# Last message pass of a two-layer graph network: online softmax in chunks of 16 pairs instead of a separate score stage; first division and norm moved into the shared feed-forward block

## The chip, the cores and the metric

One core of one Trainium2 chip runs the whole program. The metric is the device time of one execution in microseconds. The kernel before took 3726.47 us (median of three runs, 3723.8 to 3730.51 us). Its profiled execution took 3732.52 us, with a span of 3730.7 us from the first to the last instruction.

## The reference

A graph of 3125 nodes with 256 features, 50,000 edges sorted by destination, and an edge type of 8.

```
xn = norm(x)
x  = x + typed_attention(xn) + linear_attention(xn)      # layer 0: 8 heads of 32, softmax over incoming edges
xf = norm(x)
x  = x + gelu(xf W1s + b1s) W2s + b2s + routed(xf)       # shared block of width 1024; top 2 of 8 experts
xn = norm(x)
h1 = relu(gcn(xn))                                       # with self loops
hw = h1 W2
e  = leaky_relu(hw.att_src [src] + hw.att_dst [dst], 0.2)   # one score for each edge, and for each self loop
m  = segment_max(e, dst);  ex = exp(e - m[dst]);  s = segment_sum(ex, dst)
g  = relu(segment_sum(ex/s[dst] * hw[src], dst) + b2)    # the last message pass
x  = x + g + mix(xn)                                     # mix: linear attention, then an MLP of width 768
x  = x + the tokens that a score selects, through an MLP of width 1024
```

The change touches the part from `e` to `segment_sum` (the last message pass), and the step from the end of layer 0's message pass (its division by the softmax sum, the residual, `norm`) to the shared block.

## The kernel before

Nodes lie in 25 tiles of 128 (`NT`). Edges lie in 196 blocks of 256 (`NB`), and each block is cut by the destination tiles it holds edges for, which gives 220 pairs of block and tile (`G`). `find_groups` (L388) works these out on the chip, and leaves index rows in SBUF (`e.blk`, `e.tile`, `e.upto`) that the engines read into registers. It also writes two tables to HBM: `local_row` (each pair's destinations within the tile) and `low_row` (each block's sources, lower seven bits).

A message pass does for each pair: weigh the 256 gathered rows by their softmax weights (VectorE, the `msg` tile), multiply them by a one-hot matrix of the destinations that ScalarE makes (TensorE), and add the result into the tile's sum (VectorE). The rows come from an HBM table by indirect DMA, two for each block, issued by GpSimd into a ring of buffers. SyncE counts blocks as landed (`ready`) and hands buffers back (`freed`) once VectorE has weighed all pairs of a block.

All instructions are issued in the order written out in Python. Each stage (`with stage(...)`) is closed by a barrier of all engines. Code is mostly straight-line, so the 220 pairs are 220 copies of the same few instructions.

**Layer 0** (`attend`, L1255) works the softmax out online. The 220 pairs are in 14 chunks of 16 (`CHUNKS`). The source scores are columns of the gathered rows; ScalarE copies them out 22 pairs ahead (`fetch`, L1415). In seven steps, placed at the six pairs before a chunk starts (`LEAD`), the four engines transpose the chunk's scores, scan for the running maximum of each destination, carry it over from the chunk before, take the exponential and transpose the weights back. What is already in the tile's sum is scaled by `fade` when the maximum rises (L1549). The ring has 28 buffers. After it comes the stage `finish_attention0` (L1590), the stage of `layer_norm` (L186), and then `route_and_share` (L1645), in which the router's logits for all tiles come first, then per five tiles (a chunk of 640 tokens) eight up-products, Gelu, and five down-products. The routing ends in 50 indirect DMAs that scatter the tokens to the experts' rows (L1833), queued on GpSimd as soon as `slots` is known.

**The last pass** has three parts in one stage. `score2` (L2177) finds both scores of each edge by one-hot products: 49 units for the sources (256 KB of `low_row` broadcast to all partitions, one comparison, 24 products, a mask, a product with it and a reduction) and 44 units for the destinations (320 KB of `local_row`, one comparison, 10 products, one reduction). `segment_softmax` (L935) does the whole softmax at once over a [98, 2, 256] layout. `aggregate` (L1065) runs the 220 pairs, with the MLP of `mix` riding along (`MlpRide`, L1179: 78 up-products with Gelu on ScalarE, 25 down-products, spread over the pairs). The gathers start with the stage, into a ring of 20 buffers, and wait there until the softmax is done. Gathers read rows of 256 floats from `rows2`.

Of the kernel before, what the change touches and what calls it, by code (L numbers as in the profile page):

```python
# [13 lines left out]
P = 128  # L14
# [342 lines left out]
class Edges:  # L357
# [3 lines left out]
    def __init__(self, m):  # L361
        self.local = m.sb("e_local", [P, K2, G])
        self.select = m.sb("e_select", [P, 2, NB])
        self.step = m.sb("e_step", [BH, 2, BLK])
        self.back = m.sb("e_back", [BH, 2, BLK])
        self.first = m.sb("e_first", [BH, 2, BLK])
        self.last = m.sb("e_last", [BH, 2, BLK])
        self.cont = m.sb("e_cont", [H0, NB])
        self.over_prev = m.sb("e_over_prev", [H0, NB])
        self.over_this = m.sb("e_over_this", [H0, NB])  # L370
# [5 lines left out]
    def paired(self, m):  # L376
# [11 lines left out]
def find_groups(nc, c, a, e, packed, local_row, low_row):  # L388


    with Mem(nc) as m, stage(nc, "zeroed", "loaded", "iotas", "packed", "stored", "counted", "chain", "fetched", "totalled",
                             "block_made", "block_turned", "block_kept", "low_made", "pairs_made", "pairs_turned",
                             "local_made", "turned", "ends_made", "ends_turned", "ends_kept", "local_cast", "rows_out",
                             "runs_made", "runs_turned", "runs_kept") as (
            block, zeroed, loaded, iotas, packed_up, stored, counted, chain, fetched, totalled,
            block_made, block_turned, block_kept, low_made, pairs_made, pairs_turned,
            local_made, turned, ends_made, ends_turned, ends_kept, local_cast, rows_out,
# [6 lines left out]
        lowi = m.sb("g_lowi", [BH, 2, BLK], I32)  # L404
        low = m.sb("g_low", [BH, 2, BLK], BF16)
# [31 lines left out]
        edge = m.sb("g_edge", [BH, 2, BLK])  # L437
        runs = m.sb("g_runs", [BH, 2])
        rep = m.sb("g_rep", [BH, 2, 3, H0])
        rows = m.sb("g_rows", [H0, 3, NB])  # L440
        same = m.sb("g_same", [H0, NB])
        prev = m.sb("g_prev", [H0, NB])
        this = m.sb("g_this", [H0, NB])
# [8 lines left out]
        trow = m.ps("g_trow", [P, 3, 512])  # L452

        @block.sync
        def _(sp):
# [11 lines left out]
            sp.wait_ge(low_made, 1)  # L467
            for h in range(2):
                sp.dma_start(low_row[h * BH:(h + 1) * BH], low[:, h, :]).then_inc(rows_out, 16)
# [3 lines left out]
            sp.wait_ge(rows_out, 64)  # L473
# [12 lines left out]
        def _(pe):  # L486
# [16 lines left out]
            pe.wait_ge(ends_made, 1)  # L503
            for q in range(3):
# [418 lines left out]
def score_target0(nc, sc, target):  # L923


    with Mem(nc) as m, stage(nc, "chain") as (block, chain):
# [8 lines left out]
def segment_softmax(nc, tag, c, e, heads, channels, s, source, out, banks, source_made, s_made, banks_free):  # L935

# [2194 lines left out]
```

## Time and profile before

| what | value |
|---|---|
| profiled execution | 3732.52 us, span 3730.7 us |
| PE / DVE / ACT / POOL busy | 69% / 38% / 28% / 37% |
| granted TensorE clock, mean | 0.813 |
| layer 0 message pass (`attend`) | 439 to 1151 us |
| division, residual, norm, logits | 1152 to 1220 us |
| shared feed-forward block | 1220 to 1450 us |
| last pass: scores | 2694 to 2852 us |
| last pass: softmax | 2852 to 2881 us |
| last pass: 220 pairs | 2881 to 3483 us |

The times are microseconds from the first instruction. A granted clock of 1.00 is 2.4 GHz, 0.50 is 1.2 GHz. PE is TensorE, PEld its weight loads, DVE VectorE, ACT ScalarE, POOL GpSimd; a name with a q at its end is the engine's sequencer. An instruction's idle time stands in brackets with what ended it; "issue" is waiting that nothing in the profile explains.

### The profile page before, as it was taken

The page shows a single profiled execution, that of the slowest core. Times are in us where ns is not written, and L with a number is a line of the kernel's source. Part 1 is how long each engine was busy: PE and PEld are TensorE (multiplying, and loading weights), DVE is VectorE, ACT ScalarE, POOL GpSimd, SP SyncE. Part 2 cuts the span into 40 slices and gives each one's busy share as a digit, 9 for nine tenths or more (in the row PEclk, how much of TensorE's full clock was granted, in tenths as well). Part 3 has the DMA queues.
Part 4 walks back from the last instruction along what each step waited for, and adds up shares of the span by engine and source line. Part 5 has one row for each costly group of instructions (what it writes and reads, how often), then busy time and mean ns, then how long its engine had stood idle before and what let it go on. Part 6 is the DMA issues. An engine that isn't in the chain of part 4 may idle for free. (4 is left out here: it accounts for less than half of the span.)

```text
span 3730.7 us, 44933 instructions
## 1 busy us (share of the span) xinstructions
PE 2577.2 (69%) x12282; PEld 1921.9 (52%) x12282; DVE 1415.3 (38%) x3375; ACT 1062.6 (28%) x2733; POOL 1368.2 (37%) x1383
## 2 busy tenths in 40 slices
PE   2599626666655778999974577675635667676697
PEld 2465314444434657888863344453434555555575
DVE  4655224544556200000014111222547344444767
ACT  1022213333343111322322243334301333333321
POOL 1022356665640310000013666666230666565110
PEclk7599857777886889999986788787755888888899
DMA  4045433332320102565643333333264222222101
GB/s 161 19 150 184 145 82 93 90 90 81 91 64 25 51 20 84 187 196 179 193 135 103 112 91 91 89 90 92 72 188 142 85 82 84 78 84 78 60 1 35
DMA packets 241044, 370.74 MB, mean 99 GB/s; under 512 B 65140, under 2 KB 171073, under 8 KB 240836
## 3 DMA queue, kind: packets, MB, share of 16 engines
q0 software_dynamic: 63632, 179.42, 16.5%
q1 hardware_dynamic: 147694, 157.81, 13.4%
q10 hardware_dynamic: 29510, 31.06, 2.4%
q8 instruction: 92, 1.51, 0.2%
q14 instruction: 116, 0.95, 0.1%
HBM read 306.56 MB, written 61.61 MB: 99 GB/s over the span
## 5 line engine op out<-in xcount | busy, mean ns | idle before, releaser
L1089 POOL DMA_INDIRECT ag_rows<-rows,e_bsrc x392 | 387.7, 989 | 399.5 <-SPq L1100 257.0
L1307 POOL DMA_INDIRECT at_rows<-values,e_brow x392 | 396.9, 1013 | 282.8 <-SPq L1318 142.1
L2458 POOL DMA_INDIRECT cm_rows<-rows,e_bsrc x392 | 371.0, 946 | 227.7 <-issue 104.9
L1383 PE MATMUL at_part<-at_msg,x 128*128 128x265 f32 x880 | 308.0, 500 | 184.9 <-DVE at_msg L1538 114.7
L1114 PE MATMUL banks<-ag_msg,ag_one 128*128 128x258 f32 x880 | 262.6, 439 | 194.4 <-DVE ag_msg L1146 139.6
L1383 PEld LDWEIGHTS at_part<-at_msg,x 128*128 128x128 f32 x880 | 200.0, 245 | 271.0 <-issue 123.9
L1114 PEld LDWEIGHTS banks<-ag_msg,ag_one 128*128 128x128 f32 x880 | 185.9, 219 | 253.3 <-DVE ag_msg L1146 123.6
L2538 PE MATMUL cm_part<-cm_rows,cm_one 128*128 x880 | 260.3, 444 | 58.3 <-issue 35.1
L1979 POOL DMA_INDIRECT je_y<-expert_out,slots x50 | 48.4, 968 | 648.0 <-POOLq L75 613.9
L2660 DVE TENSOR_TENSOR h<-h,cm_part 128x256 f32 x220 | 92.3, 420 | 461.7 <-PE cm_part L2538 210.0
L2538 PEld LDWEIGHTS cm_part<-cm_rows,cm_one 128*128 128x128 f32 x880 | 184.9, 222 | 122.3 <-issue 96.3
L1905 PE MATMUL x_up<-x_xt,x_w 128*128 128x256 f32 x1024 | 229.4, 383 | 6.1 <-DMA x_b<-in_L_ffn_b2p 6.1
L1916 PE MATMUL x_down<-x_w,x_hid 128*128 128x256 f32 x1024 | 229.6, 382 | 4.5 <-ACT x_hid L1935 0.6
L1935 ACT ACTIVATE x_hid<-x_up,x_b 128x256 f32<-128x256 f32 x256 | 121.2, 473 | 332.0 <-PE x_up L1905 332.0
L1905 PEld LDWEIGHTS x_up<-x_xt,x_w 128*128 128x128 f32 x1024 | 196.6, 192 | 33.8 <-issue 6.5
L1916 PEld LDWEIGHTS x_down<-x_w,x_hid 128*128 128x128 f32 x1024 | 191.9, 190 | 37.0 <-ACT x_hid L1935 12.2
L1956 DVE TENSOR_TENSOR x_y<-x_down,x_b 128x256 f32<-128x256 f32 x64 | 27.2, 425 | 456.8 <-PE x_down L1916 456.8
L2549 ACT ACTIVATE cm_one<-iota,e_local 128x128 f32<-128x128 f32 x440 | 133.2, 388 | 233.5 <-DMA expert_in<-xn,slots 109.2
L1393 ACT ACTIVATE x<-iota,e_local 128x128 f32<-128x128 f32 x440 | 133.3, 387 | 186.5 <-DMA p_brow<-local_row 91.8
L830 PE MATMUL p_ring<-cat,xnt 128*128 128x512 f32 x400 | 183.5, 601 | 0.4 <-DVE p_vals L887 0.4
L1124 ACT ACTIVATE ag_one<-iota,e_local 128x128 f32<-128x128 f32 x440 | 133.3, 387 | 167.6 <-PE banks L1114 90.9
L1538 DVE TENSOR_TENSOR at_msg<-at_rows,at_w 128x528 f32<-128x528 f32 x220 | 155.2, 706 | 38.3 <-issue 24.1
(602 smaller groups left out, 4264.3 us busy)
## 6 DMA issues: line engine op xcount, KB each, us to landing
x_w<-in_L_ffn_W1p SPq DMA_DIRECT2D x32, 1024.0 KB
x_w<-in_L_ffn_W2p SPq DMA_DIRECT2D x32, 1024.0 KB
values<-p_hv ACTq DMA_DIRECT2D x25, 1088.0 KB
p_brow<-local_row SPq DMA_DIRECT2D x44, 320.0 KB, 3.6
xn_acc<-local_row SPq DMA_DIRECT2D x44, 320.0 KB
xn_acc<-low_row SPq DMA_DIRECT2D x49, 256.0 KB
expert_in<-z_z POOLq DMA_DIRECT2D x8, 1024.0 KB
x_xr<-expert_in SPq DMA_DIRECT2D x32, 256.0 KB, 2.7
```

The source lines that it names most:

```text
L830: last = pe.matmul(ring[:, b, :], xnt[:, k, t * P:(t + 1) * P], cat[:, k, b * 512:(b + 1) * 512], start=(k == 0), stop=(k == DC - 1))
L1089: pool.indirect_dma_start(rows[:, b % slots, k, :], None, table, bass.IndirectOffsetOnAxis(index[:, k, b:b + 1], 0)).then_inc(gathered[b % ...
L1114: last = pe.matmul(part[:, n % deep, 0:wide], one[:, j % 2, k, u, :], msg[:, n % 4, k, :], start=(k == 0), stop=(k == K2 - 1))
L1124: last = act.activation(one[:, j % 2, k, u, :], c.iota[:], ACT.Abs, bias=e.local[:, k, j * U + u:j * U + u + 1], scale=-1.0)
L1307: pool.indirect_dma_start(rows[:, b % RING, k, :], None, table, bass.IndirectOffsetOnAxis(e.block_row[:, k, b:b + 1], 0)).then_inc(gathere ...
L1383: last = pe.matmul(part[:, n % deep, 0:wide], one[:, n // U % 2, k, n % U, :], msg[:, n % 4, k, :], start=(k == 0), stop=(k == K2 - 1))
L1393: last = act.activation(one[:, j % 2, k, u, :], c.iota[:], ACT.Abs, bias=e.local[:, k, j * U + u:j * U + u + 1], scale=-1.0)
L1538: dve.tensor_tensor(msg[:, n % 4, :, 0:VW].rearrange("p k (h w) -> p k h w", w=HW), row.rearrange("p k (h w) -> p k h w", w=HW), w[:, pc % ...
L1905: last = pe.matmul(up_ps[:, f % 3, 0:GM], w1[:, b, k, f * P:(f + 1) * P], xt[:, b, k, :], start=(k == 0), stop=(k == DC - 1))
L1916: last = pe.matmul(down_ps[:, j, 0:D], hid[:, f, j * P:(j + 1) * P], w2[:, b, f, :], start=(f == 0), stop=(f == fb - 1))
L2458: pool.indirect_dma_start(rows[:, b % SLOTS, k, :], None, table, bass.IndirectOffsetOnAxis(e.block_src[:, k, b:b + 1], 0)).then_inc(gather ...
L2538: last = pe.matmul(part[:, n % deep, :], one[:, n // U % 2, k, u, :], rows[:, bass.ds(at[u] % SLOTS, 1), k, :].squeeze(1), start=(k == 0), ...
```

## The change

`score2`, `segment_softmax`, `aggregate` and `finish_attention0` go, and with them `low_row` and what `find_groups` prepared for them. `rows2` gets a 257th column, the source score. `attend_last` takes their place, modelled on `attend`, with one head, a ring of 28, and the MLP riding along; the destinations' scores are matched at its start, before any chunk.

```diff
-                sp.dma_start(table[lo * P:(lo + U) * P]..., out[:, lo:lo + U, 0:D])
+                sp.dma_start(table[lo * P:(lo + U) * P]..., out[:, lo:lo + U, 0:D + 1])
...
+def attend_last(nc, c, e, target, local_row, table, acc, ride):
+        @block.gpsimd                        # 196 blocks, two gathers each, ring of 28
+            for b in range(NB):
+                if b >= RING:
+                    pool.wait_ge(freed, b - RING + 1)
+                for k in range(K2):
+                    pool.indirect_dma_start(rows[:, b % RING, k, :], None, table, ...)
+        @block.tensor
+            def match(v):                    # 44 units before the pairs
+                at = several(nc, mybir.EngineType.PE, e.tile, v * U, U, NT)
+                pe.wait_ge(matcher, v + 1)
...
+                for n, tile in enumerate(at):
+                    for k in range(K2):
+                        last = pe.matmul(hits[:, v % 2, k, n, :], onet[:, v % 2, cut], target[:, tile]..., start=True, stop=True)
+            def softmax(pc, lo, m, i):
+                if i == 0:                   # waits for the copied scores and all 44 matched units
+                    pe.wait_ge(copied, lo + m)
+                    pe.wait_ge(target_kept, UNITS)
...                                         # six products of 128 columns
+            for v in range(UNITS):
+                match(v)
+            for n in range(-LEAD, G):
+                if n in step_of:
+                    softmax(*step_of[n])
+                if n < 0:
+                    continue
+                ride.multiply(pe, n)
...                                         # the pair's two products, as before
+        @block.scalar
+            for n in range(FREE - LEAD):
+                fetch(n)
+            for n in range(-LEAD, G):
+                if n == -LEAD + 1:
+                    hots(0)
+                if n >= 0 and n % U == 0 and n + U < G:
+                    hots(n // U + 1)
+                if n + FREE < G:
+                    fetch(n + FREE)
+                if n in step_of:
+                    softmax(*step_of[n])     # i = 3: Exp of the chunk's scores; i = 6: Exp of fade
+                if n >= 0:
+                    ride.shape(act, n)       # Gelu
+        @block.vector
+            dve.memset(acc, 0.0).then_inc(cleared, 1)
+            prepare(0)
+            for v in range(UNITS):
+                if v + 1 < UNITS:
+                    prepare(v + 1)
+                keep(v)
...
+            for n in range(-LEAD, G + 2):    # softmax steps, weigh(n), ride.add(n), add_up(n - 2)
```

The down-products of the riding MLP use one PSUM bank instead of two. In `route_and_share`, VectorE now divides, adds the residual and normalises five tiles at a time; the root is taken on GpSimd, TensorE turns the tiles between the products, and the logits come in the third chunk:

```diff
+            def prepare(g):                  # five tiles: divide, add, statistics, normalise
+                dve.tensor_tensor(v, v, den[:, of, :]..., ALU.mult).then_inc(divided, 1)
...
+                mo.variance(dve, link, g * U, U, varied)
+                dve.wait_ge(rooted, g + 1)
+                mo.refine(dve, link, g * U, U)
...
+            for g in range(3):
+                prepare(g)
+            dve.wait_ge(loaded, 16 * len(loads))
+            for t in range(2):
+                add(t)
+            prepare(3)
+            for t in range(2, U):
+                add(t)
+            prepare(4)
+            for t in range(U, 2 * U):
+                add(t)
...
+    turn_at = {2 + t: t for t in range(U, NT)}   # steps between the products
+    route_at = NT + 2                            # the logits, at step 27 of 65
+    PLACED = 2 * U                               # placement after the down-product of tile 10, was tile 2
```

`find_groups` loses 8 instructions of `low`, `edge` and `rep`, and the block from L642 to L660 (`e.step`, `e.back`, `e.first`, `e.last`, `e.cont` and the like). `gcn_to_gat` loses the split of the source score into three bf16 parts.

## Rows read from the trace of the kernel before

**Rows 1.** The page, busy time and share of the span of each engine.
```profile
PE 2577.2 (69%) x12282; PEld 1921.9 (52%) x12282; DVE 1415.3 (38%) x3375; ACT 1062.6 (28%) x2733; POOL 1368.2 (37%) x1383
```
**Rows 2.** Windows: length; PE, PEld, DVE, ACT, POOL busy (records); clock, DMA share, GB/s.
```profile
523.00:1093.00 570.00, 345.77 (x1133) 230.89 (x1132) 275.62 (x669) 206.53 (x656) 342.64 (x335) 0.76 0.32 88
1093.00:1151.00 58.00, 46.06 (x162) 30.98 (x160) 40.71 (x97) 24.81 (x70) 1.30 (x2) 0.82 0.02 6
2881.00:3446.00 565.00, 375.46 (x1355) 295.96 (x1356) 234.56 (x639) 205.06 (x503) 348.96 (x352) 0.82 0.28 82
```
**Rows 3.** The same windows, only the weighing instruction (L1538, L1538, L1146) of VectorE.
```profile
523.00:1093.00 570.00, 133.32 (x189) 0.76 0.32 88
1093.00:1151.00 58.00, 21.84 (x31) 0.82 0.02 6
2881.00:3446.00 565.00, 137.51 (x199) 0.82 0.28 82
```
**Rows 4.** Timeline, start of the last pass: start, duration, engine, line, operation, [idle before <-releaser].
```profile
2694.88 1.00 POOL L1089 DMA_INDIRECT ag_rows<-rows,e_bsrc  x1 [35.80 <-POOLq L60]
...
2744.20 0.18 PE L2229 MATMUL banks<-own,xn_acc 128*128 128x25 bf16 x1 [2.62 <-issue]
...
2744.27 0.95 POOL L1089 DMA_INDIRECT ag_rows<-rows,e_bsrc  x1 [0.31 <-issue]
...
2751.25 0.36 DVE L2285 TENSOR_TENSOR q_mask<-q_mask,banks 128x200 f32<-128x200 f32 x1 [35.60 <-remote]
...
2880.94 0.69 DVE L1146 TENSOR_TENSOR ag_msg<-ag_rows,scores 128x512 f32 x1
```
**Rows 5.** Windows, the matching units of the last pass without gathers.
```profile
2752.00:2852.00 100.00, 64.78 (x1528) 59.66 (x1529) 84.33 (x270) 0.00 (x0) 0.00 (x0) 0.50 0.77 240
```
**Rows 6.** Timeline, layer 0's first chunk: its scores on TensorE, its first weighed message.
```profile
507.09 1.22 PE L1331 MATMUL at_turn<-ident,at_src 128*128 128x128 f32 x4 [73.98 <-ACT at_src L1415]
...
523.38 1.95 DVE L1538 TENSOR_TENSOR at_msg<-at_rows,at_w 128x528 f32<-128x528 f32 x3 [0.99 <-ACT at_w L1431]
```
**Rows 7.** One line each: the riding MLP's down-products and its table load.
```profile
L1220 PE MATMUL banks<-ff_w,mr_hid x300: 377/379/797, 2931.4 to 3471.2; 128*128 128x256 f32 x150
...
L1232 ACT ACT_TABLE_LOAD  x1: 1283/1283/1283, 2893.1 to 2893.1; - x1
```
**Rows 8.** Timeline, from the end of layer 0's pass to the shared block.
```profile
1152.28 0.18 DVE L1599 COPY degree<-acc 128x25 f32<-128x25 f32 x1 [1.17 <-PEq L75]
...
1161.21 6.89 DVE L1609 TENSOR_TENSOR x<-xnt,acc 128x3200 f32<-128x3200 f32 x2
...
1198.72 21.47 PE L1687 MATMUL r_ps<-wr,xnt 128*128 128x8 f32 x100 [2.88 <-PEq L60]
...
1220.05 15.37 PE L1696 MATMUL ff_up<-xnt,ff_w 128*128 128x320 f32 x49
```
**Rows 9.** Timeline, last block: five tiles' statistics, turned tiles, first up-product.
```profile
3495.18 1.73 DVE L2879 BATCH_NORM_STATS2 fi_st<-x 128x6 f32<-128x256 f32 x5
...
3500.61 0.69 PE L2753 MATMUL fi_turn<-ident,fi_slot 128*128 128x128 f32 x2 [17.70 <-DVE fi_slot L2890]
...
3507.00 11.14 PE L2783 MATMUL fi_up<-xnt,fi_w 128*128 128x320 f32 x32 [0.61 <-ACT xnt L2802]
```
**Rows 10.** Windows, shared block: its second chunk, and the third to fifth.
```profile
1258.40:1341.00 82.60, 39.99 (x146) 30.70 (x145) 6.07 (x18) 6.34 (x8) 48.56 (x50) 0.71 0.22 80
1341.00:1450.00 109.00, 104.38 (x433) 81.58 (x431) 11.78 (x31) 19.04 (x24) 0.00 (x0) 1.00 0.00 1
```
**Rows 11.** Timeline, VectorE's first instruction after the scatter in the second chunk.
```profile
1327.37 0.42 DVE L1748 TENSOR_TENSOR x<-x,ff_down 128x256 f32<-128x256 f32 x1 [65.76 <-DMA w<-in_L_gnn_W]
```
**Rows 12.** Timeline of `find_groups`: removed block's start, what the next part waits for, its start.
```profile
110.90 0.42 DVE L642 TENSOR_SCALAR g_edge<-g_edge 98x512 f32<-98x512 f32 x1
...
112.86 0.33 ACT L545 COPY g_runrows<-g_turn 1x220 f32<-1x220 f32 x1
...
117.98 0.24 DVE L662 MEMSET e_same<- 1x220 f32 x1
```

More of the change, by code:

```diff
@@ new lines, in _ @@
+        @block.sync
+        def _(sp):
+            units = local_row.rearrange("(b g) e -> b (g e)", g=U)
+            for v in range(UNITS):
+                if v >= 3:
+                    sp.wait_ge(matcher, v - 2)
+                sp.dma_start(brow[:, v % 3, :], units[v:v + 1].broadcast_to([P, BT * P])).then_inc(row_in[v % 3], 16)
+            for b in range(NB):
+                sp.wait_ge(gathered[b % RING], 16 * K2 * (b // RING + 1))
+                sp.sem_inc(ready, 1)
+                if FREE <= b < NB - RING + FREE:
+                    pairs = sp.value_load(e.upto[0:1, b - FREE:b - FREE + 1], min_val=1, max_val=G)
+                    sp.wait_ge(weighted, pairs)
+                    sp.sem_inc(freed, 1)
@@ new lines, in _ @@
+            dve.memset(acc, 0.0).then_inc(cleared, 1)
+            prepare(0)
+            for v in range(UNITS):
+                if v + 1 < UNITS:
+                    prepare(v + 1)
+                keep(v)
+            dve.wait_ge(cleared, 1)
+            blks, tiles = [], []
+            for n in range(-LEAD, G + 2):
+                if n in step_of:
+                    softmax(*step_of[n])
+                if 0 <= n < G:
+                    if n % U == 0:
+                        blks = several(nc, mybir.EngineType.DVE, e.blk, n, U, NB - 1)
+                    weigh(n, blks[n % U])
+                    ride.add(dve, n)
+                if n >= 2:
+                    if (n - 2) % U == 0:
+                        tiles = several(nc, mybir.EngineType.DVE, e.tile, n - 2, U, NT)
+                    add_up(n - 2, tiles[(n - 2) % U])
@@ L1714, in _, with keep, beside @@
         def _(act):
-            act.wait_ge(lowered, 1)
-            act.activation(logits[:], logits[:], ACT.Exp).then_inc(exped, 1)
+            def keep(t):
+                act.wait_ge(turned, t + 1)
+                for k in range(DC):
+                    last = act.copy(xnt[:, k, t * P:(t + 1) * P], turn[:, k * P:(k + 1) * P])
+                last.then_inc(kept, 1)
+            def beside(s):
+                if s in turn_at:
+                    keep(turn_at[s])
+                if s == route_at + 2:
+                    act.wait_ge(lowered, 1)
+                    act.activation(logits[:], logits[:], ACT.Exp).then_inc(exped, 1)
+            for t in range(U):
+                keep(t)
+            act.wait_ge(loaded, 16 * len(loads))
             for j in range(NT // U):
@@ L1808, in _ @@
             dve.tensor_scalar(expert[:], gid[:], float(NX - 1), None, ALU.min)
-            for t in range(3, NT):
+            for t in range(PLACED + 1, NT):
                 add(t)
@@ L3016, in program @@
             e.typed(m0)
-            e.paired(m0)
             g = m0.sb("g0", [P, DC, D])
```

818 lines of the change are left out of this document (341 added, 477 removed).

## The prediction

> **What bounds the kernel now.** I read the page's busy times first [rows 1]: no engine is busy over 69% of the span, so the question is for each stage what its order of work waits for. The stages' windows come next [rows 2]. In both message passes GpSimd is the busiest sequencer: its gathers take 0.95 us with 0.30 us between them [rows 4], 1.25 us from start to start. Layer 0's pass has 335 of them in 570 us, 419 us of streaming, and 151 us in which GpSimd is held back; the last pass has 352 in 565 us, 440 and 125 us [rows 2]. VectorE weighs 189 pairs in the first window and 199 in the last [rows 3]: 3.02 and 2.84 us a pair. Once the gathers are through, layer 0's pass takes 58 us for 31 pairs, 1.87 us each [rows 2, 3], with the same work per pair. So the pairs are not bound by their arithmetic.
>
> The timeline shows by what [rows 4]. While the first 40 gathers stream, from 2694.9 to 2745.2, TensorE issues its small products one by one, up to 2.6 us apart, with "issue" before each; VectorE sits idle for 35.6 us and goes on at 2751.25, some 6 us after the last gather. The shared block shows it again: its chunk with the 50 scatters takes 82.6 us, the three after it 109 us, 36.3 each, and VectorE is idle for 65.8 us until after the scatter [rows 10, 11]. I read it thus: while GpSimd streams indirect DMAs, straight-line code reaches the other engines late, and it catches up when GpSimd pauses. The page's instruction queues, which are DMA queues too, fit that; no row proves it.
>
> Here the Trainium skill speaks against my reading (Runtime: NRT & Kernel Launch, Instruction fetch mechanics): each sequencer fetches its next block of code while it executes the present one, so that fetching is mostly hidden. The trace disagrees with "hidden" wherever indirect DMAs stream; were the rule right here, rival 3 below would hold.
>
> **`find_groups`.** The eight instructions of `low`, `edge` and `rep` lie beside the fetch of `got`, and give nothing: its landing is late next. The block from L642 to L660 runs from 110.90 to 117.98; what follows it waits for the run rows, copied by 113.2 (112.86 + 0.33) [rows 12]. Gain 4.7 us; bounds 3 and 7.
>
> **Division, norm, logits.** Now from 1152.28 to the first up-product at 1220.05, 67.8 us [rows 8]. After the change one group of five tiles must be ready. Degree, sum and reciprocal stay, 2.1 us to 1154.4. The division of all 25 tiles then runs to 1161.2, and the two additions take 6.9 us [rows 8]; a fifth of both is 2.8 us. From the statistics to the first turned tile is 5.4 us in the last block, which has this very order with the root on GpSimd, and 6.4 us more to the first up-product [rows 9]. Sum: 1154.4 + 2.8 + 5.4 + 6.4 = 1169. The weights' load, started at 1152 instead of 1169, lies beside it. That is 51 us sooner. It is paid back in part inside the block:
> - the logits, 21.5 us for 100 records on a half-speed clock [rows 8], some 11 us at full clock, between products;
> - 20 tiles to turn: 0.66 us each on a half clock by the last block's rows (0.69 for the first) [rows 9], 0.4 at full clock, 8 us;
> - the first chunk starts on a half clock: 32 records in 11.1 us there [rows 9] against 49 in 15.4 at 1220 [rows 8]. I take 6 us for the chunk;
> - `add(2)` stands behind `prepare(3)`, about 10 us by the sum above: the fifth down-product waits some 3 us, and TensorE behind it;
> - Exp among the Gelus: two table loads of 1.3 us [rows 7].
>
> Together 31 us, so a gain of 20. The scatter moves from the second chunk to the fourth and costs the same 82.6 - 36.3 = 46 us there; it fits, since about 70 us of products follow it. Bounds: 5 (the turned tiles stall products as well) and 35 (turns and logits hidden under the products' waits).
>
> **Last pass, until the first message.** Now 2694.9 to 2880.9, 186 us [rows 4]. `gcn_to_gat` ends 1 us sooner. The ring of 28 lets 56 gathers stream, 70 us, to 2764; with the same 5 to 6 us of catching up TensorE is free at 2769. By then it may have issued what it issues now, some 90 records, of which register loads take a part: 6 of 44 units. Each of the other 38 broadcasts 128 x 1280 bf16, 328 KB. At the 240 GB/s of the window in which 576 KB a unit of both kinds move [rows 5] that is 1.36 us, at best 1.2; VectorE's share falls (0.55 + 0.22 us of 1.9). 38 x 1.25 = 47 us, to 2816. The first chunk takes 16.3 us from its scores to the first message in layer 0 [rows 6], and one table load of 1.3 us more: 2834, 47 us sooner than now. The 16 fetches and 5.7 us of clearing are hidden under the gathers. Bounds 2815 and 2850.
>
> **Last pass, the pairs.** No row has Gelu riding and the chunks' softmax together. Streaming costs 336 x 1.25 = 419 us again for 189 pairs. The held-back time I scale by how many instructions must come through, for which records stand: layer 0 has 1133 + 669 + 656 = 2458 in its window for 151 us, 61 ns each; the last pass 1355 + 639 + 503 = 2497 for 125 us, 50 ns each [rows 2]. The new pass, from layer 0's: TensorE loses the mix products (150 records in 220 pairs) and gains the MLP (300 down [rows 7] and 312 up), and its scores need 12 records where scores and masks took 10 to 12: 1550. VectorE gains the weight column's copy for each pair and 50 additions for 25: 880. ScalarE gains 67 Gelus and the table loads: Exp comes twice for each of 14 chunks, and by the due lists a Gelu lies between nearly all, 54 changes of table where there are 2, 48 of them in the window: 770. Sum 3200 x 50 to 61 ns = 160 to 195, I take 178. 419 + 178 = 597 us for 189 pairs, 3.16 a pair. The last 31 pairs: 58 us [rows 2] and a few us of the MLP, 62. So 659 us against 602 now, ending at 2834 + 659 = 3493, against 3483. The pass loses 10 us: what the front gives is taken back by slower pairs. Bounds: 580 us (no more held back than now) and 740 (below). The down bank used singly costs nothing: products of one tile are due two pairs after those of the other. The 257th column adds 4 bytes to 1024; 1088-byte rows stream at the same 1.25 us.
>
> **Sum.** -4.7 - 20 + 10 = -15 us on the profiled 3732.5, so 3717.5. The median lies 6 us under the profiled time: 3711.
>
> **Rivals.**
> 1. *The tables* (slower). ScalarE issues in order: behind each load wait the fetches, the one-hots and the slopes that VectorE waits for. If all 54 loads of 1.28 us [rows 7] lie on the path, 69 us: 3780. For: ScalarE feeds both TensorE and VectorE in each chunk. Against: it is busy 36% of layer 0's window [rows 2]. From about 23 us on, a third of them, the change is slower. The same time comes out if TensorE's idle time per pair in layer 0 (224 us in 189 pairs, 1.19) stays and the MLP's work adds: 346 us, plus some 0.23 us each for 530 records, less 30 for the mix, plus 224: 662 for 189 pairs. The Trainium skill (ScalarE: Activation LUTs, What ACT_TABLE_LOAD costs) puts 2.66 us on each change, as the engine also drains. By it the 54 changes would be 144 us and the time 3855. The rows here show 1.28 for the load and no drain by itself.
> 2. *The pairs keep today's pace.* The held-back time is set by waits that overlap, not by records: 189 pairs in 570 as in layer 0, tail 58, ending at 2834 + 628 = 3462, 31 us sooner than forecast: 3680. For: layer 0 and the last pass differ in work and little in time. Against: the tail, at 1.87 us, shows that neither is floored by gathers (2.2 us a pair).
> 3. *Late code is no cost of the gathers.* Then matching starts at once: 44 x 1.25 = 55 us, done at 2755, first message at 2772, 62 us before the forecast's 2834: 3650. Rows 4 and 10 speak against it.
> 4. *The shared block gains nothing*, since turns and logits take all back: 3731, no change.
>
> **Chances.** Forecast 0.48 (its own range 3690 to 3735), rival 1 in whole or in part 0.29, rival 2 0.15, rival 3 0.03, rival 4 0.05. A difference of 0.2%, 7.5 us, can be told from none. Of the forecast's 0.48, 0.33 lies under 3719, 0.09 within the band and 0.06 over it. Faster 0.33 + 0.15 + 0.03 = 0.51, same 0.09 + 0.03 + 0.03 = 0.15, slower 0.34. Range 3672 to 3775: rival 2 within its lower end, rival 1 nearly whole within its upper.
>
> **What would show it.** The first up-product of the shared block at about 1165 (5 us sooner by `find_groups`), the scatter's chunk the fourth and 46 us longer than the others. In the last pass: TensorE crawling until the 56th gather, the first message 140 us after the pass's start, 3.1 to 3.2 us a pair while gathers go, under 2.3 after. If ScalarE is busy over half of the pass and VectorE waits longest for it, rival 1 holds. If matching runs at full pace beside the gathers, my reading of the stalls is wrong, and with it the largest term.

## The result: slower by 0.75%, and the profile after

The kernel before took 3723.83 us in the median of 7 runs, the changed one 3749.57 (3743.44 to 3768.7, 7 runs): ratio 1.0075, 95% interval 1.0054 to 1.0096, 26 us slower where I forecast 13 faster. The profiled execution of the changed kernel took 3744.88 us with a span of 3743.1 us, 12.4 longer than before's. The other 13 of the 26 lie between the profiled runs and the medians: this one is 5 us under its kernel's median, that of before 9 over its own.

The page's busy times of the changed kernel, against [rows 1]:

```profile
PE 2592.5 (69%) x11392; PEld 1908.8 (51%) x11392; DVE 1416.3 (38%) x3494; ACT 1161.7 (31%) x3025; POOL 1385.7 (37%) x1389
```

ScalarE has 99 us more, the riding MLP's table loads among them. By the traces, from each stage's first to its last instruction, the 12.4 us come out so: everything up to the end of layer 0's pass -4.6; from there to the first expert 311.6 to 298.5, -13.1; from there to the last pass's first gather -3.0; the last pass until its first message 186.0 to 161.3, -24.7; its pairs 600.1 to 657.5, +57.4; the rest +0.4.

Timeline of the shared block, its first turned tile and first up-product, against [rows 8]:

```profile
1158.25 0.69 PE L1704 MATMUL r_turn<-ident,xn 128*128 128x128 f32 x2 [12.44 <-DVE xn L1827]
...
1164.65 15.74 PE L1730 MATMUL ff_up<-xnt,ff_w 128*128 128x320 f32 x49 [0.61 <-ACT xnt L1754]
```

That is the 1165 of the forecast. From it to the first expert's product the block now takes 277.8 us where it took 240.1: 37.7 are paid back. The logits took most of what this is over the forecast's 31:

```profile
1253.18 17.50 PE L1715 MATMUL r_ps<-r_wr,xnt 128*128 128x8 f32 x100
```

They were put at 11 us for a full clock; the clock granted in this stretch was 0.62. The scatter's chunk is the fourth, 1309.1 to 1393.4, about 48 us longer than the last (46 forecast).

Windows of the last pass (columns as in [rows 2]): the first 56 gathers, the stall behind them, the rest of the matching, the first chunk's softmax, then the pairs with gathers and without.

```profile
2674.20:2747.00 72.80, 5.88 (x80) 5.06 (x80) 10.89 (x15) 0.00 (x0) 55.95 (x56) 0.50 0.52 150
2747.00:2753.00 6.00, 0.00 (x0) 0.00 (x0) 0.04 (x1) 0.00 (x0) 0.00 (x0) 0.50 0.08 23
2753.00:2822.00 69.00, 26.55 (x360) 22.78 (x360) 24.81 (x73) 2.92 (x15) 0.00 (x0) 0.50 0.48 158
2822.00:2835.50 13.50, 4.36 (x25) 2.81 (x24) 5.70 (x24) 7.53 (x21) 0.00 (x0) 0.63 0.00 1
...
2835.50:3426.00 590.50, 402.59 (x1573) 300.48 (x1573) 286.84 (x874) 290.62 (x767) 343.72 (x335) 0.84 0.28 76
3426.00:3493.50 67.50, 54.59 (x228) 41.97 (x228) 44.08 (x133) 38.67 (x89) 0.94 (x1) 0.85 0.02 5
```

80 TensorE records are 8 of 44 units while gathers stream (6 forecast); VectorE is free at 2753, 79 us after the start. The other 36 units take 69 us, 1.92 each. The timeline inside the first window shows what the stall now looks like:

```profile
2703.26 0.22 DVE L1502 TENSOR_REDUCE al_dst<-al_part 128x20 f32<-128x60 f32 x1 [10.55 <-DMA cm_rows<-rows,e_bsrc]
2703.40 0.56 DVE L1498 TENSOR_SCALAR al_one<-al_msg,part 128x1280 bf16<-128x1280 bf16 x1
2704.09 0.71 PE L1366 MATMUL al_part<-target,al_one 128*128 x10 [10.53 <-DVE al_one L1498]
2728.46 0.22 DVE L1502 TENSOR_REDUCE al_dst<-al_part 128x20 f32<-128x60 f32 x1 [24.51 <-DMA cm_rows<-rows,e_bsrc]
...
2752.96 0.22 DVE L1502 TENSOR_REDUCE al_dst<-al_part 128x20 f32<-128x60 f32 x1 [23.82 <-DMA cm_rows<-rows,e_bsrc]
```

The reduction needs only a unit's products, and those of its unit were done before 2704.8. It starts at 2728.46. The releaser named is a DMA of an earlier stage, which says only that no recorded event of this one released it. In [rows 4] TensorE was the engine that crawled; here it is VectorE, and TensorE waits for its one-hots.

The first chunk's scores come behind a wait that the forecast had hidden:

```profile
2813.50 1.07 ACT L1450 COPY al_src<-al_rows 128x2 f32 x5 [146.69 <-SPq L1350]
2824.19 1.03 PE L1379 MATMUL al_turn<-ident,al_src 128*16 128x128 f32 x4 [2.18 <-ACT al_src L1450]
```

ScalarE's fetches wait until SyncE counts landed blocks. SyncE does so only behind its 44 row loads, the last of which it issues at 2812.9, so the 16 fetches are not hidden under the gathers. Here they cost 2 us, since the last unit is kept at 2822.2.

### The profile page after: what moved, and what is told of

Same layout as the page of the kernel before. It is cut to its first block and busy times, and to the rows that moved or that the text cites. A ratio compares the mean times of both kernels' runs of the same rounds, so it can differ in the third digit from the quotient of the medians.

```text
span 3743.1 us, 43166 instructions
## 1 busy us (share of the span) xinstructions
PE 2592.5 (69%) x11392; PEld 1908.8 (51%) x11392; DVE 1416.3 (38%) x3494; ACT 1161.7 (31%) x3025; POOL 1385.7 (37%) x1389
## 3 DMA queue, kind: packets, MB, share of 16 engines
q1 hardware_dynamic: 140414, 144.87, 12.4%
## 5 line engine op out<-in xcount | busy, mean ns | idle before, releaser
L1338 POOL DMA_INDIRECT al_rows<-rows,e_bsrc x392 | 400.6, 1022 | 389.1 <-SPq L1354 239.4
L1420 PE MATMUL al_part<-al_msg,al_one 128*128 128x258 f32 x880 | 256.9, 430 | 92.3 <-DVE al_msg L1574 61.2
L1420 PEld LDWEIGHTS al_part<-al_msg,al_one 128*128 128x128 f32 x880 | 180.6, 214 | 137.5 <-DVE al_msg L1574 61.4
L1432 ACT ACTIVATE al_one<-iota,e_local 128x128 f32<-128x128 f32 x440 | 133.2, 388 | 123.3 <-PE al_part L1420 75.3
```

The costliest lines, as they stand in the source:

```text
L1338: pool.indirect_dma_start(rows[:, b % RING, k, :], None, table, bass.IndirectOffsetOnAxis(e.block_src[:, k, b:b + 1], 0)).then_inc(gathere ...
L1420: last = pe.matmul(part[:, n % deep, 0:wide], one[:, n // U % 2, k, n % U, :], msg[:, n % 4, k, :], start=(k == 0), stop=(k == K2 - 1))
L1432: last = act.activation(one[:, j % 2, k, u, :], c.iota[:], ACT.Abs, bias=e.local[:, k, j * U + u:j * U + u + 1], scale=-1.0)
```

## The experiments

The kernel before ran beside each of them, in five sessions, with medians of 3748.1, 3742.6, 3715.7, 3718.4 and 3739.7 us, so only ratios are compared across sessions. Of the profiles I compare two lengths: front (first gather to first message; 186.0 before, 161.3 after) and pairs (first to last message; 600.1 and 657.5). In the five kernels of the first three sessions whose last pass has all gathers and every step of the changed kernel's loop (one with Relu for Gelu), the pairs took 672 to 679 us: the profile of the changed kernel was a short one. slope_dve, with the changed kernel's ratio, had 653.1 in the fourth session, so single profiles of this loop scatter by some 20 us. The old loop's lie at 600.1, 600.9 and 600.9.

### One part alone

block_only has the old last pass and the new shared block, pass_only the reverse:

```
 # block_only: the kernel before, with
-finish_attention0(nc, acc0, xnt, x, degree)
-layer_norm(nc, "ln1_", c, x, xnt, xn)
-route_and_share(nc, c, xnt, x, xn, wr, weights, best, ...)
+route_and_share(nc, c, acc0, degree, xnt, x, xn, ..., weights, loads, best, ...)
 # pass_only: the changed kernel, with the lines of "-" for that of "+"
```

> The kernel before with the shared block's part of the change alone: division, norm, turns and logits inside the shared feed-forward block; find_groups and the last pass stay as before. Theory A (the whole loss lies in the last pass): first up-product of the shared block at about 1169, 51 us sooner; the experts begin 13 us sooner (1447 for 1460) and the rest follows unchanged: span 3716 to 3719, time 3710 in the median, ratio 0.996 to 0.997. Theory B (the gain of the block is given back behind it, since later stages wait for something else): the experts begin sooner but the span stays within 3 us of 3730.7, ratio 0.999 to 1.001.

> The changed kernel with the division, norm and shared block of before: only find_groups and the last pass are changed. Theory A (the whole loss lies in the last pass): find_groups gives 4.7 us, the pass from its first gather to the last weighed pair takes 821 us where it took 789: the span is 3730.7 - 4.7 + 32 = 3757, ratio 1.007 to 1.011. Theory B (the pass's loss comes with the block's change, by another placing in memory or of code): the pass takes under 805 us here and the ratio is under 1.004.

block_only: ratio 0.9955 (0.9937 to 0.9973), 17 us faster; first up-product 20.8 us after the end of layer 0's pass, where it was 71.5; 299.4 us from there to the first expert (before 311.6); last pass 186.4 and 600.9 as before. pass_only: 1.0117 (1.009 to 1.0143), 44 us slower; front 162.9, pairs 674.1. The two sum to 27 us, the changed kernel's 26. So the whole loss lies in the last pass. The pass alone costs 49 us (44 and the 4.7 of `find_groups`), dearer than theory A's 32 us by the 17 us that its pairs are longer than in the profile I took the 32 from.

### Tables

```
-            attend_last(..., MlpRide(xnt, x, ACT.Gelu, weights))
+            attend_last(..., MlpRide(xnt, x, ACT.Relu, weights))
```

> The changed kernel with Relu for Gelu in the MLP that rides in the last pass (leaves Gelu out): the riding function no longer takes ScalarE's table from Exp, so 54 table loads of 1.28 us fall to 2 or so. Theory R (records: what is held back goes by the number of instructions): 52 fewer of 3200, 3 us, at most 10 us shorter; the pairs stay at 3.05 to 3.15 us while the gathers go. Theory T (tables on the path): VectorE waited 90 us for al_slope on ScalarE in the pass of the changed kernel, and the loads stand ahead of it; 23 to 69 us shorter, ratio 0.988 to 1.001 against the kernel before.

Windows of the pairs while gathers go, pass_only and then ride_relu:

```profile
2866.00:3474.00 608.00, 409.47 (x1570) 304.33 (x1570) 287.29 (x874) 291.44 (x767) 339.90 (x336) 0.82 0.28 74
```

```profile
2850.70:3466.00 615.30, 409.91 (x1573) 304.21 (x1574) 286.80 (x875) 231.51 (x722) 338.93 (x335) 0.81 0.27 73
```

ScalarE is 60 us less busy and the pairs take 677.8 us, not fewer; ratio 1.0087 (1.0056 to 1.0119). The tables cost nothing that can be measured, and by the two intervals not more than some 10 us: rival 1, which needed 23, has fallen. That ScalarE had idle time to put the loads in fits this and was not tested. The forecast's sign for rival 1 had half come: ScalarE was busy 49% of the window, and VectorE did wait longest for it. By the 2.66 us for each change in the Trainium skill (ScalarE: Activation LUTs, What ACT_TABLE_LOAD costs) some 140 us would have come off, and the run disagrees with that as a price for the pass.

### What holds the others back while gathers stream

hold delays the gathers. hw_all and soft_plain replace them by plain copies of as many rows and bytes, with fixed rows in order for the scattered ones, the first from other queues and the second from GpSimd:

```
 # hold, in GpSimd's loop over blocks
+                if b == 1:
+                    pool.wait_ge(target_kept, UNITS)
 # hw_all: GpSimd's gathers go; ScalarE's queue (28 blocks) and SyncE's (the rest)
+                act.dma_start(rows[:, b % RING, k, :], table[(b % NT) * P:(b % NT + 1) * P])...
+                sp.dma_start(rows[:, to % RING, k, :], table[(to % NT) * P:(to % NT + 1) * P])...
 # soft_plain, on GpSimd
-                    pool.indirect_dma_start(rows[:, b % RING, k, :], None, table, ...)
+                    pool.dma_start(rows[:, b % RING, k, :], table[(b % NT) * P:(b % NT + 1) * P])...
```

> The changed kernel with GpSimd waiting, after block 0 of the last pass, until all 44 matching units are kept. Theory C (late code while GpSimd streams indirect DMAs): matching runs at its own pace of 1.4 to 2.05 us a unit from the start and is done 80 to 90 us after the pass's start (now 148), with no idle stretch of VectorE over 3 us in it; then 28 gathers must come, 35 us, before the first chunk's scores, so the first message comes 135 to 170 us after the start (now 161), and the time is within 20 us of the changed kernel's. Rival D (the holes of 24 us in matching have another cause, the row loads or TensorE's registers): holes of over 10 us stay in the matching, and the first message comes over 185 us after the start.

> The changed kernel with the last pass's 392 gathers replaced by plain copies of as many rows and bytes, issued by ScalarE's queue (first 28 blocks) and SyncE's (the rest); GpSimd does nothing in the pass (leaves out the index: fixed rows are fetched). Theory G (it is GpSimd's streaming of indirect DMAs that makes the others' code late): matching runs at 1.4 to 2.05 us a unit from the start, first message 105 to 115 us after the start (now 161), and the pairs run at 2.0 to 2.4 us as the last 31 do now; the pass is over 150 us shorter. Rival D (the traffic on the DMA engines makes it late, whoever issues it): matching shows the holes of 10 to 24 us again, and the pairs stay at 3.0 us or more.

> The changed kernel with the last pass's 392 gathers issued by GpSimd as before but as plain copies of fixed rows, of the same bytes (leaves out the index). Theory I (it is the indexed gathers' stream that holds the others back): matching at 1.4 to 2.05 us a unit from the start, first message 105 to 120 us after it, pairs 570 to 590 us as with the plain copies of the other queues. Theory Q (any transfer whose descriptors GpSimd writes does it): holes of over 10 us in the matching again while the first 56 are issued, and pairs of 640 us or more.

hold: windows of its matching, and of the 45 gathers that come after it:

```profile
2661.00:2752.00 91.00, 32.44 (x440) 27.77 (x440) 35.68 (x89) 0.19 (x1) 2.23 (x3) 0.50 0.49 163
2752.00:2807.00 55.00, 0.65 (x4) 0.46 (x5) 0.00 (x0) 2.91 (x15) 41.59 (x45) 0.50 0.39 103
```

All 44 units are kept in the 82.4 us from 2668.6 to 2751.0 (1.87 each), and VectorE's reductions wait for TensorE alone, 53.0 us in 44 times. Then come the gathers. The first 14 of ScalarE's fetches in that window follow them, one in 2.5 us, as they must; the next, the last that the first chunk's scores need, comes 18 us later:

```profile
2787.91 0.19 ACT L1452 COPY al_src<-al_rows 128x2 f32 x1 [2.60 <-issue]
2806.11 0.20 ACT L1452 COPY al_src<-al_rows 128x2 f32 x1 [18.00 <-issue]
2806.36 1.03 PE L1381 MATMUL al_turn<-ident,al_src 128*16 128x128 f32 x4 [55.36 <-ACT al_src L1452]
```

TensorE's 4 products in these 55 us are no sign that it was held: it had none to make before that fetch. The stall is that of the fetch; whether ScalarE was held or SyncE, which counts the landed blocks for it, the rows don't tell. So the stall went with the gathers, and the first message came 170.5 us after the start: ratio 1.0121 (1.009 to 1.0153). Moving them only moves the stall.

hw_all, then soft_plain, while the first 56 copies are made:

```profile
2676.00:2700.00 24.00, 5.21 (x72) 4.48 (x72) 10.86 (x16) 0.00 (x0) 0.00 (x0) 0.53 0.90 288
2700.00:2745.00 45.00, 16.81 (x230) 14.45 (x230) 16.42 (x47) 0.00 (x0) 0.00 (x0) 0.50 0.76 256
```

```profile
2667.00:2690.00 23.00, 5.90 (x80) 5.04 (x80) 11.59 (x17) 0.00 (x0) 23.00 (x42) 0.50 0.99 341
2690.00:2766.00 76.00, 28.13 (x368) 23.86 (x369) 24.59 (x73) 3.30 (x17) 7.90 (x15) 0.50 0.57 186
```

With the DMA engines 0.76 to 0.99 busy, where the gathers made it 0.52, matching runs at full pace: the 44 reductions lie within 86.0 us in hw_all and 87.7 in soft_plain. The first message comes 106.5 and 109.1 us after the first copy; pairs 571.6 and 576.4 us; ratios 0.9666 (0.9589 to 0.9743) and 0.9711 (0.9677 to 0.9744). Theories G and I hold as to who: neither the traffic nor transfers that GpSimd issues do it, but its indexed gathers. (The index and the scattered rows went together; they weren't tried apart.) The pairs' 2.6 us each were not foreseen (2.0 to 2.4).

### The pace of the matching, and a part of the gathers held

```
 # match_const, TensorE
-                at = several(nc, mybir.EngineType.PE, e.tile, v * U, U, NT)
+                at = [v * U % NT + i for i in range(U)]
 # hold22, GpSimd
+                if b == FREE:
+                    pool.wait_ge(w_kept, 1)
```

> The changed kernel with the tile of each target product in the matching fixed in the code instead of loaded into TensorE's registers (leaves out which tile: the scores are those of other targets); five register loads a unit fewer, which I read as the 1.31 us between two units. If they set the pace: the units that follow the gathers go at 1.1 to 1.4 us instead of 1.87, first message 15 to 25 us sooner after the start (136 to 146 for 161). Rival: the row loads set it (three slots of 320 KB): the pace stays within 0.2 us of 1.87 and the first message within 7 us of 161.

> The changed kernel with GpSimd waiting, after block 21 of the last pass, until the first chunk's weights are kept; nothing is left out. By the late-code theory the 44 first gathers stream for 55 us, VectorE is free 61 us after the start with 7 or 8 of 44 units kept, the rest take 36 x 1.87 = 67 us, and the first message comes 17 us later, 145 us after the start (now 161); the pairs, with gathers streaming at full rate for longer, take 660 to 690 us. Time 0 to 15 us under the changed kernel's, ratio 1.003 to 1.008 against the kernel before. Rival: the ring's lead of six more blocks is needed, and the pairs get 15 us or more longer: ratio over 1.010.

Two units in the changed kernel, late in the matching, with no gathers about:

```profile
2794.11 0.71 PE L1366 MATMUL al_part<-target,al_one 128*128 x10 [1.31 <-DVE al_one L1498]
2794.86 0.22 DVE L1502 TENSOR_REDUCE al_dst<-al_part 128x20 f32<-128x60 f32 x1 [1.34 <-PE al_part L1366]
2795.00 0.55 DVE L1498 TENSOR_SCALAR al_one<-al_msg,part 128x1280 bf16<-128x1280 bf16 x1
2796.16 0.71 PE L1366 MATMUL al_part<-target,al_one 128*128 x10 [1.34 <-DVE al_one L1498]
```

TensorE starts 0.6 us after the one-hot it is said to wait for, 1.34 after its own last product. In match_const:

```profile
2768.00:2818.00 50.00, 13.79 (x324) 11.11 (x325) 22.52 (x67) 1.61 (x9) 0.00 (x0) 0.50 0.60 198
```

```profile
2802.08 0.43 PE L1366 MATMUL al_part<-target,al_one 128*128 128x6 bf16 x10 [0.79 <-DVE al_one L1498]
2803.27 0.43 PE L1366 MATMUL al_part<-target,al_one 128*128 128x6 bf16 x10 [0.76 <-DVE al_one L1498]
```

32 units in 50 us, 1.54 each for 1.92, and the front is 146.7 us. The pace fell between the two ranges on record (1.1 to 1.4; within 0.2 of 1.87): the tile registers did set it, together with products that are shorter by 0.28 us a unit with a fixed tile, and then something else takes over, the row loads by VectorE's waits:

```profile
2801.47 0.55 DVE L1498 TENSOR_SCALAR al_one<-al_msg,part 128x1280 bf16<-128x1280 bf16 x1 [0.54 <-DMA al_msg<-local_row]
...
2824.58 1.04 PE L1379 MATMUL al_turn<-ident,al_src 128*16 128x128 f32 x4 [6.27 <-ACT al_src L1450]
```

The second line shows why the front gave no more: the units are kept by 2818.6, and the scores wait 6 us longer for the fetches behind SyncE's row loads. Ratio 1.0062 (1.004 to 1.0085), with pairs of 679.0.

hold22: front 144.4 us, within 1 of the forecast; pairs 674.1; ratio 1.0102 (1.0052 to 1.0152). The front's 17 us can't be seen in the time, whose interval is too wide to say whether they were lost.

### The pairs' own floor

no_stream and before_no_stream gather only what first fills the ring; ride_none drops the MLP; bare does both:

```
 # no_stream; before_no_stream the same with slots
-            for b in range(NB):
-                if b >= RING:
-                    pool.wait_ge(freed, b - RING + 1)
+            for b in range(RING):
...
-                sp.wait_ge(gathered[b % RING], 16 * K2 * (b // RING + 1))
+                if b < RING:
+                    sp.wait_ge(gathered[b % RING], 16 * K2 * (b // RING + 1))
 # ride_none
-                ride.multiply(pe, n)
-                    ride.shape(act, n)
-                    ride.add(dve, n)
```

> The changed kernel with only the first 28 blocks of the last pass gathered; the 168 later ones are left out (the messages are weighed from old rows). Front as it is: first message about 161 us after the start. Theory G or D (streaming holds the pairs back): the 220 pairs then run at 2.0 to 2.3 us each, 440 to 500 us for what takes 658 to 678. Theory W (the pairs are bound by the work and the waits among the engines, with softmax and MLP added): they stay at 2.8 us or more, over 600 us.

> The changed kernel without the MLP that rides in the last pass (leaves it out): 612 products, 78 Gelus, 50 additions and 53 table loads fewer. Theory R (what is held back goes by the instructions that must come through, 50 to 61 ns each): 793 fewer, 40 to 48 us shorter pairs, 615 to 635 us. Theory E (the work of TensorE is on the path, 612 x 0.38 = 230 us): the pairs get 100 us or more shorter. Theory S (the softmax chain through the engines sets the pace, not the ride): under 20 us shorter.

> The kernel before with only the first 20 blocks of the last pass gathered (leaves out the 176 later ones; the messages are weighed from old rows). Its 220 pairs took 600 us. The changed pass without its later gathers took 576 us where it takes 658 to 679 with them, so 82 to 103 us are the streaming's. Theory F (the softmax raised the floor, the streaming's share is the same in both): the pairs take 490 to 530 us here, and the floor rose by 45 to 85 us. Theory K (the old pass has the same floor, and what changed is what the streaming costs): 560 us or more.

> The changed kernel with only the first 28 blocks gathered and without the riding MLP (leaves out both). With the MLP the 220 pairs took 576 us without the later gathers, and 642 us without the MLP but with gathers. Theory A (the two add up: the MLP costs what it cost beside the gathers, 16 to 41 us): 535 to 560 us. Theory B (without streaming TensorE's work is on the path, 612 products of 0.38 us = 230 us, and much of it goes with the MLP): under 500 us.

Windows of all 220 pairs, in no_stream, before_no_stream and bare:

```profile
2850.70:3427.10 576.40, 439.93 (x1797) 334.76 (x1798) 328.06 (x1007) 329.38 (x856) 0.00 (x0) 0.86 0.01 1
```

```profile
2859.60:3234.20 374.60, 334.63 (x1483) 277.88 (x1484) 252.78 (x706) 218.91 (x542) 0.00 (x0) 0.99 0.00 1
```

```profile
2832.10:3308.80 476.70, 335.15 (x1185) 221.83 (x1186) 306.08 (x956) 229.07 (x725) 0.00 (x0) 0.79 0.01 2
```

Ratios 0.9807 (0.9745 to 0.987), 0.9401 (0.9364 to 0.9438) and 0.9571 (0.9539 to 0.9603). ride_none: pairs 642.4, ratio 0.9966 (0.9938 to 0.9995), 41 us under the changed kernel. That is theory R's saving (40 to 48), though the pairs are not at its 615 to 635. no_stream and before_no_stream fell outside both of their theories; bare is theory B's. The old loop's floor, its time without gathers, is 375 us; the new one's is 576, 202 more. With gathers the difference is 57 to 79. The MLP is worth 100 us of the floor and 37 (679.0 in the same session, less 642.4) with gathers. The floor is also what soft_plain's pairs take, 576.4 us, and hw_all's 571.6, with all the bytes moving: what the pairs lose to the stream, 82 to 103 us, is lost to the indexed gathers, and none of it to the traffic.

### Which engine's order makes the new floor

```
 # slope_dve: the slope of a chunk's scores
...
-                    act.activation(slope[0:m, :], turn[0:m, 0:BLK], ACT.Copy, scale=SLOPE).then_inc(sloped, 1)
...
+                    dve.tensor_scalar(slope[0:m, :], turn[0:m, 0:BLK], SLOPE, None, ALU.mult).then_inc(sloped, 1)
 # spread: one pair's one-hots at each n, not ten at every fifth
-                if n >= 0 and n % U == 0 and n + U < G:
-                    hots(n // U + 1)
+                if n >= 0 and n + U < G:
+                    spread_hots(n)
 # where hots waits for multiplied (j - 1) * U, the pair just before n, spread_hots has
+                if n >= U:
+                    act.wait_ge(multiplied, n - U + 1)
 # both, both_no_stream: the two together, without and with the edit of no_stream
```

> The changed kernel with the slopes of each chunk's scores multiplied by VectorE (0.4 us more on it) instead of ScalarE. Theory H (ScalarE's order of work holds the chunk's first step back: its slope stands behind a block of one-hots, and VectorE waits 7.5 us for it in 12 of 14 chunks): the wait shrinks to what TensorE needs, 2 to 4 us, and the pairs get 20 to 60 us shorter (610 to 655), ratio 0.992 to 1.002. Rival P (the wait only moves: TensorE's scores or a later step come no sooner, and streaming fills what is left): under 15 us shorter.

> The changed kernel with ScalarE's one-hots made for one pair at a time, five pairs ahead, instead of ten in a row at every fifth pair, so that it need not wait for TensorE's last product each time (69 us in 21 waits in the changed kernel's pass). Theory H: these waits go to under 15 us, and the pairs get 15 to 50 us shorter, ratio 0.994 to 1.003. Rival P: ScalarE's idle time only moves to other waits and the pairs stay within 10 us.

> The two edits together, slopes on VectorE and one-hots pair by pair; nothing is left out. Theory H: pairs 590 to 640 us, ratio 0.984 to 0.998. Rival P: pairs over 645 us, ratio over 1.0. If it is under 0.9955 it beats the kernel before with the shared block's part alone.

> The two edits with only the first 28 blocks gathered (leaves the later ones out). The floor was 576 us. Theory H: 430 to 520 us, since the two waits made 140 us of it. Rival P: over 550 us.

The longest waits in the changed kernel's pairs (engine, line, what it waited for: us in total, times, longest):

```profile
POOL al_rows L1338 <- SPq L1354: 239.4, 48, 89.6
...
DVE al_s L1515 <- ACT al_slope L1457: 90.3, 12, 9.8
ACT al_one L1432 <- PE al_part L1420: 69.3, 21, 9.6
```

and in slope_dve, then in spread:

```profile
ACT al_one L1432 <- PE al_part L1420: 72.0, 22, 10.4
...
DVE al_slope L1510 <- PE al_turn L1379: 63.0, 9, 10.1
```

```profile
ACT mr_hid L926 <- PE al_up L906: 127.0, 23, 15.8
...
DVE al_s L1528 <- ACT al_slope L1457: 61.1, 10, 8.6
```

slope_dve: the wait moved from ScalarE to TensorE's scores, pairs 653.1, ratio 1.0076 (1.0047 to 1.0106): nothing gained. spread: ScalarE's wait for the last product is gone from the list, and its wait for the MLP's up-products has grown from 42.7 us to 127.0; pairs 641.6 in the same session, ratio 1.0029 (1.0013 to 1.0044), 17 us under the changed kernel's. both: 641.8 and 1.0033 (1.0015 to 1.0051), no more than spread, and short of theory H. both_no_stream: 506.0 us of pairs, ratio 0.9665 (0.9633 to 0.9698), so the two edits take 70 us off the floor, and some 16 off the time.

### The same edit in all passes

block_spread is block_only, all_spread is the changed kernel, both with `spread_hots` in all three passes.

> The kernel before with the shared block's part of the change, and ScalarE's one-hots made pair by pair in all three message passes (nothing left out). With the old last pass ScalarE waited 91 us for TensorE before its one-hots, but its floor is low already (375 us of 600). By the rule of a third: layer 0's pass, which has the softmax in its loop, gains 10 to 35 us as the new last pass did (16 to 36), the others 0 to 12 each: ratio 0.980 to 0.992, under the 0.9955 of the block alone. Rival: the streaming fills all of it in passes that are bound by it, the ratio stays at 0.993 to 0.998.

> The changed kernel with ScalarE's one-hots made pair by pair in all three message passes (nothing left out). With the last pass alone the ratio was 1.0029. If layer 0's pass gains as the new last pass did, 10 to 35 us there and 0 to 12 in the convolution's: ratio 0.990 to 1.000; the difference to the kernel with the old last pass and the same edits stays 20 to 35 us. Rival: no gain in the other passes, 1.000 to 1.005.

block_spread: ratio 0.9868 (0.9844 to 0.9891), 49 us faster than before, 33 more than block_only gained, and the fastest version that computes everything. all_spread: 0.9979 (0.9962 to 0.9995). Layer 0's messages took 598.9 and 607.7 us; in the 18 kernels without the edit there 607.6 to 635.7, in the mean 625.5: some 22 us shorter. The old last pass's pairs stayed at 600.9 and the convolution's pass was no shorter. Beside the same edits the new last pass still costs 41 us against the old (0.9979 less 0.9868, of 3740; 20 to 35 expected), with the 4.7 us of `find_groups` in its favour.

## Why the prediction was wrong

- **`find_groups`**: right, -4.7 forecast, -4.6 read.
- **Shared block**: mechanism and start right (1165); 37.7 us were paid back for the 31 forecast, so 13 gained for 20. The logits make 6.5 of the 6.7 us (17.5 at a clock of 0.62 for 11 at full clock). Alone the part gave 17, with 10 to 24 by its interval.
- **Until the first message**: the step that failed first. "38 x 1.25 = 47 us" was taken from the bandwidth of a window with both kinds of units [rows 5]; the 36 units left took 69 us, 1.92 each, and the front gave 25 and not 47. Matching was not held by its row loads but by TensorE, whose sequencer loads five tile registers between two units; with fixed tiles (match_const) a unit took 1.54, and only then did the row loads hold it, still above 1.25. The stall itself came nearly as forecast (8 units, free after 79 us; 6 and 74). "The 16 fetches are hidden" was wrong too, for 2 us here and 6 in match_const.
- **The pairs**: 659 forecast, 657.5 in the profile, but 672 to 679 in those of the first three sessions, so the term was up to 20 us short, and right for a wrong reason. I added streaming time to a share for each record. The runs don't bear out that sum: with floors of 375, 477, 506 and 576 us the pairs take 600, 642, 642 to 654 and 658 to 679. In this range a microsecond of floor costs about a third of one; this is read off single profiles that scatter by some 20 us, and holds for this loop and this stream. Plain copies of the same bytes added nothing to the floor, so it is not streaming time that belonged in the sum, but what indexed gathers hold back. I had no floor, though the pairs behind the last gather come near it (1.87 us each in layer 0 [rows 2, 3]; the old last pass's floor is 1.70), and I used them for the tail only. That the term fell near the truth is a coincidence of sizes.
- **Sum**: -15 forecast, +12 in the profiles; 22 of the difference lie in the front and 7 in the block. From there to the median's +26, 9 us are those by which the profile of before lies over its median, and 5 those by which the changed kernel's lies under. Its short pairs may be why, since pass_only's long ones account for its 44 us; no run ties the pairs to the median. The answer was on the slower side, but by neither of its rivals: rival 1 (tables) costs nothing, rival 2's pace was not kept, rival 4 was wrong (the block gains 17), rival 3 was wrong (without indexed gathers matching does start at once, with them it doesn't).
- **"Late code"**: that the others are held while GpSimd streams indexed gathers is shown, three ways: TensorE in the kernel before, VectorE in the changed one, and ScalarE's fetches in hold; with plain copies the changed kernel's stalls are gone. That it is their code which comes late is not shown. Traffic on the DMA engines does not do it, and an instruction fetch that these carry ought to have suffered from a share of 0.99 as from 0.5; this is argued. The Trainium skill's rule that fetching is mostly hidden (Runtime: NRT & Kernel Launch, Instruction fetch mechanics) agrees with hw_all and soft_plain. What the indexed gathers do to the other engines, by late code or otherwise, stays open.

## What to carry to other kernels

Before pricing what an edit adds to a loop beside a stream of gathers, find the loop's floor without the stream and ask which share of a change to it can reach the time: here a third. Read a pace from the sequencer's own rows (the idle time before each group on the engine) before you take it from bandwidth. And a wait of an in-order engine for the very last product of another (one-hots in blocks of ten) is cheap to loosen: in all passes it gave 33 us beside the shared block's part, which alone gave 17.

## What the runs showed of the hardware

While GpSimd issued indexed gathers back to back (0.95 us each with 0.30 between), VectorE stood 24 us before a 0.22 us reduction, and ScalarE's fetches stood still for 18 us before a 0.20 us copy. TensorE in the kernel before took 32.6 us, from the first line here to the end of the second, over 24 products of one unit, which have no wait between them; with the gathers over, 24 take 0.79 (third line):

```profile
2718.98 0.20 PE L2229 MATMUL banks<-own,xn_acc 128*128 128x25 bf16 x1 [0.54 <-issue]
...
2751.20 0.38 PE L2229 MATMUL banks<-own,xn_acc 128*128 128x25 bf16 x8 [0.52 <-issue]
...
2753.39 0.79 PE L2229 MATMUL banks<-own,xn_acc 128*128 128x25 bf16 x24
```

The same bytes as plain copies, from GpSimd too (0.54 us each to issue), did nothing of the kind: in soft_plain matching kept its pace, and the pairs took what they take with no stream, 576.4 us. The Trainium skill (SBUF — State Buffer, Who interferes with whom) allows one conflict only, a lock on the port pair that VectorE shares with GpSimd. TensorE, which the same table gives ports of its own, was held as well, and so was a reduction that reads PSUM; by these rows the lock is not the whole cause. What is the rest was not tried.
